# GpSimd's order in one self-attention step: reciprocal deviation behind the low part of the probabilities and the add

## What was changed

In GpSimd's program for the self steps, the two calls of norm_factor get separate conditions. That of step 2 (TURNED - 1) stays where it was. That of step 10 (PREP2), for the first batch row of the cross-attention, is issued after the low part and the add of that step, where it was issued before them. The other engines' programs are as they were.

```diff
@@ -1384,7 +1384,7 @@
                     stage_q(f2, s + 2 - NS)
                 if p == 2 and b >= 1:
                     write_back(f, b - 1, 1 - par)
-                if normed_in(s):
+                if s == TURNED - 1:
                     norm_factor(*normed_in(s))
                 if s == PREP2 + 1:
                     stage_q(f2, 0)
@@ -1395,6 +1395,8 @@
                     p_low(f, s)
                 if s >= 2:
                     add_product(f, s - 2, e, (s - 2) // NP % 2)
+                if s == PREP2:
+                    norm_factor(*normed_in(s))
                 if s == TURNED + 1:
                     pool.wait_ge(f.add_done, s + 3)
                     unit_rows()
```

## What the kernel has to compute

```python
def _ln(x, g, b):
    mu = jnp.mean(x, axis=-1, keepdims=True)
    var = jnp.mean(jnp.square(x - mu), axis=-1, keepdims=True)
    return (x - mu) * jax.lax.rsqrt(var + EPS) * g + b

def _attn(x, ctx, Wq, Wk, Wv, Wo, bo):
    q = (x @ Wq).reshape(b, n, HEADS, DHEAD)
    k = (ctx @ Wk).reshape(b, m, HEADS, DHEAD)
    v = (ctx @ Wv).reshape(b, m, HEADS, DHEAD)
    sim = jnp.einsum('bihd,bjhd->bhij', q, k) * scale
    attn = jax.nn.softmax(sim, axis=-1)
    out = jnp.einsum('bhij,bjhd->bihd', attn, v).reshape(b, n, INNER)
    return out @ Wo + bo

h = _ln(x, g1, be1)
x = _attn(h, h, Wq1, Wk1, Wv1, Wo1, bo1) + x           # self-attention
h = _ln(x, g2, be2)
x = _attn(h, context, Wq2, Wk2, Wv2, Wo2, bo2) + x     # cross-attention
h = _ln(x, g3, be3)
y = h @ Wp + bp
a, gate = (y[..., :FF_HID], y[..., FF_HID:])
x = a * jax.nn.gelu(gate, approximate=False) @ W2 + b2 + x
```

## The kernel as it stood

| | before |
|---|---|
| time, median of 3 runs | 495.13 us (494.93 to 496.26) |
| profiled execution, its time | 495.39 us |
| its span (slowest core, core 6) | 493.5 us; all cores 491.6 to 493.5 |
| PE busy | 481.0 us (97%) |
| DVE busy | 375.6 us (76%) |
| ACT busy | 317.8 us (64%) |
| POOL busy | 145.9 us (30%) |
| chain that ended last | PE 87%, issue 4%, POOL 3%, DVE 3%, ACT 2% |
| mean granted clock by core | 0.996 to 0.997, core 3 1.000 |

### Profiler output for the unedited kernel

One profiled execution on the slowest core, in us unless ns is written; L12 is line 12 of the kernel. 1 busy time (PEld: TensorE's weight loads), 2 busy tenths in 40 slices (PEclk: granted clock), 3 DMA queues, 4 the chain that ended last, 5 costly groups with the idle time before them and its releaser, 6 DMA issues.

```text
span 493.5 us, 7871 instructions; the slowest of 8 cores (491.6 to 493.5 us)
## 1 busy us (share of the span) xinstructions
PE 481.0 (97%) x2800; PEld 395.4 (80%) x2800; DVE 375.6 (76%) x645; ACT 317.8 (64%) x461; POOL 145.9 (30%) x207
## 2 busy tenths in 40 slices
PE   7899998999999999999999999999999999999997
PEld 7799997977787778777878777777877787877776
DVE  3698887778978778787878787888878787878354
ACT  3577885755666756666566666676666656666663
POOL 4459986554502230303020114112010101011011
PEclk9999998999999999999999999999999999999999
DMA  7950004200000000000000000000000000000000
GB/s 172 194 99 3 1 2 101 65 3 0 1 0 2 0 1 0 1 1 1 1 1 0 1 0 2 1 1 0 0 1 0 2 1 1 0 1 0 1 1 23
DMA packets 10066, 8.47 MB, mean 17 GB/s; under 512 B 5868, under 2 KB 9068, under 8 KB 10028
## 3 DMA queue, kind: packets, MB, share of 16 engines
q1 hardware_dynamic: 9596, 7.83, 7.9%
q10 hardware_dynamic: 432, 0.14, 0.2%
HBM read 7.71 MB, written 0.26 MB: 16 GB/s over the span
## 4 chain that ended last, share of the span: by engine, by line
PE 87%; issue 4%; POOL 3%; DVE 3%; ACT 2%; DMA 1%; POOLq 0%; DVEq 0%; ACTq 0%
PE psS L392 10%; PE psO L500 10%; PE psO L507 10%; PE psO L502 9%; PE psB L465 5%; PE psB L463 5%; PE psB L462 5%; PE psA L465 5%; PE psA L463 5%; PE psA L462 5%; PE psM L531 3%; PE psB L531 2%; PE psA L426 2%; PE psM L367 1%; PE psM L371 1%
## 5 line engine op out<-in xcount | busy, mean ns | idle before, releaser
L974 DVE TENSOR_REDUCE mx<-psS 128x1 f32<-128x402 f32 x256 | 137.7, 569 | 45.9 <-PE psS L392 45.5
L1016 DVE TENSOR_TENSOR PL<-Pf,PH 128x1024 fp32r<-128x1024 f32 (+1 forms) x123 | 149.0, 1211 | 19.7 <-ACT PH L835 18.1
L1417 POOL TENSOR_TENSOR xacc<-osum,xacc 128x256 f32<-128x256 f32 x30 | 30.1, 1003 | 278.1 <-ACT osum L821 160.6
L833 ACT ACTIVATE Pf<-psB 128x1024 f32<-128x1024 f32 (+1 forms) x56 | 54.0, 964 | 54.6 <-PE psB L465 54.3
L833 ACT ACTIVATE Pf<-psA 128x1024 f32<-128x1024 f32 (+1 forms) x56 | 54.0, 965 | 52.0 <-PE psA L465 51.8
L500 PE MATMUL psO<-PH,cvH 128*97 128x512 f32 (+1 forms) x208 | 85.8, 412 | 0.5 <-ACT osb L842 0.5
L502 PE MATMUL psO<-PH,cvL 128*96 128x512 f32 (+1 forms) x208 | 81.9, 394 | 0.0
L392 PE MATMUL psS<-cTH,qH 96*128 96x402 f32 x256 | 74.6, 352 | 1.3 <-issue 0.9
L507 PE MATMUL psO<-PL,cvH 128*97 128x512 f32 (+1 forms) x208 | 66.4, 394 | 0.0
L392 PEld LDWEIGHTS psS<-cTH,qH 96*128 96x128 f32 x256 | 47.9, 189 | 16.1 <-issue 2.1
L835 ACT ACTIVATE PH<-psA 128x1024 fp32r<-128x1024 f32 (+1 forms) x56 | 53.6, 957 | 0.0
(11 more groups left out here) (181 smaller groups left out, 859.5 us busy)
## 6 DMA issues: line engine op xcount, KB each, us to landing
cT_in<-in_ctxT SPq DMA_DIRECT2D x2, 600.4 KB
c_in<-in_ctxN SPq DMA_DIRECT2D x2, 576.0 KB
wvo<-in_wo SPq DMA_DIRECT2D x1, 512.0 KB, 12.7
raw_b<-in_wqT SPq DMA_DIRECT2D x2, 256.0 KB, 9.6
raw_a<-in_wo SPq DMA_DIRECT2D x2, 256.0 KB, 6.4
wqk<-in_wp SPq DMA_DIRECT2D x1, 512.0 KB, 3.7
wqk<-in_wq SPq DMA_DIRECT2D x1, 384.0 KB, 6.3
wqk<-in_wk SPq DMA_DIRECT2D x1, 384.0 KB, 8.0
```

What stands on the lines that cost most here:

```text
L833: nc.scalar.activation(Pf[b][0:rows, 0:w], src, ACT.Exp).then_inc(f.exp_done, 1)
L974: nc.vector.tensor_reduce(mx[:, f.chunks[c][0], i:i + 1], psS[:, c % 2 * BANK:c % 2 * BANK + SW], AX.X, ALU.max).then_inc(f.s_used, 1)
L1016: nc.vector.tensor_tensor(PL[b][0:rows, 0:w], Pf[b][0:rows, 0:w], f32(PH[b][0:rows, 0:w]), ALU.subtract).then_inc(f.pl_rdy, 1)
L1417: nc.gpsimd.tensor_tensor(xacc[par][:, :, :], osum[hh][:, :, :], xacc[par][:, :, :], ALU.add).then_inc(f.add_done, 1)
```

## Forecast, written ahead of the run

The prediction had TensorE leading the chain of waits from around self step 10 to the end. It summed 1.98 + 1.4 - 0.5 = 2.9 us, kept 2.8, and forecast 492.3 us, range 491.2 to 494.2.

## On the chip

New time over old: 0.9939, so faster.

The changed kernel took 492.20 us (median of 7 runs, 491.93 to 494.57), against 495.45 us for the kernel before, measured beside it (median of 7, 494.77 to 496.85). The ratio is 0.9939, with a 95% interval of 0.9919 to 0.9959: faster, by 3.25 us between the medians (the ratio is not formed from these two medians, whose quotient is 0.9934). The prediction was 492.3 us with a range of 491.2 to 494.2.

The account below looks back on a forecast made before the run.

Parts of the forecast that it names:

- the low part could start at about 74.0 us and end at 76.4 us: GpSimd, self step 10: the low part fills idle time instead of running from 77.97 to 80.32 us.
- TensorE's wait of 1.98 us: Around self step 10, TensorE stands still until GpSimd's low part lands; the change takes this 1.98 us away.
- the factor would hardly be later: GpSimd, step 10: the reciprocal deviation still starts when VectorE's variance comes, near 77.3 us, after the add ends at about 77.1.
- the fall of TensorE's clock behind the wait: Core 6, the 4.80 us after the wait: clock 0.64 costs about 1.7 us; 1.4 us counted as gained.
- a new wait of 0.5 us ahead of the transposes of the normalised rows: TensorE arrives earlier while VectorE must first do the normalising, accumulation and maxima rows; counted as 0.5 us lost.
- The discount to 1.4 us: Of the clock fall's 1.7 us on core 6, 1.4 counted, as it should go on most cores.
- The prediction's 2.9 us, cut to 2.8 for what might be given back: Whole gain: 1.98 + 1.4 - 0.5 = 2.9 us, of which 2.8 us should stay to the end.
- most of the gain to stay: From this stretch to the end TensorE leads the chain of waits, so 2.8 of 2.9 us should stay.
- The way that could have led to no gain: GpSimd's moved work delays VectorE's variance; the factor comes late, TensorE waits as long at the transposes, losing clock: 495.4 us.

## Afterwards

### Why the prediction was right

The main cause of the gain of 3.25 us (495.45 to 492.20 us) is that GpSimd's subtraction for the low part of the probabilities is no longer held behind the reciprocal deviation, which had to wait for VectorE's variance. TensorE needed the low part; it did not need the factor until later. Between the scores of steps 11 and 12 TensorE gained 3.33 us: 1.77 us is idle time, and 1.56 us is a fall of its clock that the idle time brought on. Where only the low part was put ahead of the factor, the kernel took 492.46 us against 495.35; where only the add was put ahead, it took 495.36 us, the same as before.

Point by point:

- The prediction said that the low part could start at about 74.0 us and end at 76.4 us, and that this takes away TensorE's wait of 1.98 us. It ran from 74.07 to 76.46 us, and the wait is gone on all cores.
- It said that the factor would hardly be later, since it waits for the variance anyway. It started 0.11 us later on a core that was itself 0.10 us later. The add in between ended at 77.17 us and the factor began at 77.41, so some 0.2 us were to spare.
- It put the fall of TensorE's clock behind the wait at 1.7 us, from a granted clock of 0.64 (full speed and half speed mixed) over 4.80 us, and counted 1.4 us. With the wait left in place and filled with matmuls of zeros, the clock stayed at 1.00, the scores of two steps came 7.65 us apart instead of 9.21, and the time fell to 493.9 us: the fall costs 1.56 us and comes from the idle time. The discount to 1.4 us was not needed. The Trainium skill says the same in "TensorE: Matmul & The Clock Gate", section "What's actually happening": the granted share of clock pulses follows how busy the array has been recently. The runs agree: 0.64 behind the idle time, 1.00 where it was filled.
- It counted a new wait of 0.5 us ahead of the transposes of the normalised rows. It is 0.20 us. The prediction gave no working for the 0.5, and did not say that the normalising would become shorter. That is what kept the wait small: freed from GpSimd's long subtraction and from the add behind it, the normalising took 1.07 us instead of 2.52, and the maxima rows were ready at 80.80 us. With 2.52 us the wait would have been about 0.20 + 1.45 = 1.65 us; this is an estimate, and no run had that case.
- The sum of the measured terms is 1.98 + 1.56 - 0.20 = 3.34 us. Between the scores of steps 11 and 12 the trace of core 6 shows 9.21 - 5.88 = 3.33 us. The prediction's 2.9 us, cut to 2.8 for what might be given back, was some 0.4 us low: the clock's term was 0.16 us too small and the new wait 0.30 too large, and both errors went the same way. That the forecast time of 492.3 us still came within 0.1 us of the measured 492.20 is in part luck, since it was counted from 495.13 us and the kernel before took 495.45 beside the change.
- It expected most of the gain to stay because TensorE leads from there to the end. All of it stayed: from the scores of step 12 to the end core 6 took 493.5 - 85.16 = 408.3 us before and 490.0 - 81.93 = 408.1 us after, and the other cores lie between 408.1 and 408.5 us in both.

The way that could have led to no gain was named as a delay of the variance and a wait at the transposes. It did not come: VectorE's statistics on core 6, taken while GpSimd subtracts and then adds, kept the lengths that they had before the change (0.48 and 0.25 us for two operations each).

```profile
76.25 0.48 DVE L1053 BATCH_NORM_STATS2 stats<-x_all 128x6 f32<-128x128 f32 x2
76.87 0.25 DVE L1058 BATCH_NORM_AGGREGATE mv<-stats 128x2 f32<-128x6 f32 x2
```

But the wait at the transposes is real as a second chain. When a subtraction of 1.90 us was added behind the factor in the changed kernel, TensorE's wait there grew from 0.20 to 0.84 us, the scores of steps 11 and 12 came 0.65 us further apart, and the time was 493.04 us. In the kernel before, that chain was hidden behind the longer wait for the low part, though not by much. On its core 3, whose clock stayed up, the maxima rows were ready at 82.20 us and the transposes began at 82.61 us without a wait:

```profile
81.79 0.41 DVE L996 TENSOR_TENSOR mR<-psS,max_row 66x256 fp32r<-66x256 f32 x1
...
82.61 0.38 PE L541 MATMUL psS<-ident,xn 128*128 128x128 f32 x2
```

The change had to shorten both chains, and did so because one and the same GpSimd operation lay on both.

What stays open: before the change the clock fell on seven of eight cores, and with only the add moved on seven of eight again (another core was spared), behind the same wait of 1.98 us. It is not a property of one core: over the 20 executions of the kernel before that were timed beside the experiments, between none and five of the eight cores had a mean granted clock of 1.000, and each core was among them at least three times. No run tells what spares a core.

### What to carry to other kernels

An in-order engine that waits for a late input should first do the work whose inputs are there and for which the busiest engine waits; look for an idle time on one engine, right ahead of an operation that releases TensorE, with both inputs of that operation long ready. Count a wait of TensorE with what its clock costs behind it, by the granted clock of the window after it: here 1.56 us on top of 1.98. And before you call the gain the length of the wait, find the next input in line, since it sets how much of it you keep.

### What the runs showed of the hardware

Idle time of TensorE as short as 1.98 us was followed by a lower granted clock on seven of eight cores (0.64 to 0.76 in the window from 80.4 to 85.2 us, which the cores pass up to 1.8 us apart), and a wait of 0.84 us on none. Filling 1.95 us of it with matmuls of zeros kept the clock at 1.00.

A GpSimd subtraction holds up some VectorE operations and not others. The two normalising operations, from SBUF to SBUF, on core 6, before and then after (durations in ns, shortest, median, longest):

```profile
L1067 DVE TENSOR_SCALAR xn<-x_all,mv,rstd x2: 774/1300/1826, 78.6 to 80.3; 128x128 f32<-128x128 f32 x2
```

```profile
L1067 DVE TENSOR_SCALAR xn<-x_all,mv,rstd x2: 364/574/783, 78.7 to 79.4; 128x128 f32<-128x128 f32 x2
```

Before, the first began at 78.58 us and took 1826 ns, which is until 80.40 us, just after GpSimd's subtraction ended (80.32 us). It was the same with a shorter subtraction beside it: 1370 ns beside the added one of 1.90 us, and 783 ns in the changed kernel, beside one of 0.73 us. Each time, on the cores shown above, it ended 0.08 to 0.09 us behind GpSimd's operation. Operations that read PSUM beside the long subtraction kept their lengths (0.43 and 0.69 us, as in the kernel before, where GpSimd stood idle beside them), and so did the statistics, which read SBUF (0.48 and 0.25 us). In the changed kernel:

```profile
74.72 0.43 DVE L986 TENSOR_TENSOR vst<-psS,vst 128x256 fp32r<-128x256 f32 x1 [0.44 <-ACT vst L791]
75.64 0.69 DVE L961 TENSOR_TENSOR qL<-psM,qH 128x512 fp32r<-128x512 f32 x1 [0.50 <-ACT qH L785]
```

The Trainium skill describes this in "SBUF — State Buffer", section "SBUF: two separate sides": GpSimd shares a pair of SBUF ports with VectorE operations that run in a two-port mode or have two inputs in SBUF, and whichever of the two engines starts first holds the pair for its whole instruction while the other is blocked. The 1826 ns agree with the hold, but the held operation ended only 0.08 us after GpSimd's, sooner than the 364 ns that such an operation takes where it is not held. That the normalising runs in a two-port mode is not shown by any run here.
